# ScalarE's top-32 masks in four pieces, and row-grouped spreading products in a deformable convolution

## The diff under test

In the heads ScalarE makes each of its masks in four pieces of 784 columns, one after each copy of a piece of scores, and starts four tiles behind instead of after the last copy three tiles behind. In the deformable stage the spreading matrix is stored once per 32 rows, and one tap is spread by four products of 32 rows each, one per row group of TensorE and one per bank, instead of four products of 128 rows that are zero outside 32. VectorE's multiplication takes two pairs of images at once, and the opening product with zeros (`none`) falls away. The preparation of the next chunk keeps its order. The same spreading in the seldom used path for far offsets changes likewise.

```diff
-BEHIND = 3
+BEHIND = 4
+QUARTERS = 4
...
-            def mask(tile):
+            def mask(tile, quarter):
                 i, t = divmod(tile, NT)
                 rows = tile_rows(t)
-                act.wait_ge(found, tile + 1)
-                if mask_freed(tile):
-                    act.wait_ge(e_mm, mask_freed(tile))
-                act.activation(mask_at(tile)[0:rows, :], m.S[0:rows, slot(tile), :], ACT.Relu,
-                               bias=m.M8[0:rows, side(i), t, 31:32], scale=-1.0).then_inc(z_act, 1)
+                cols = slice(TOK // QUARTERS * quarter, TOK // QUARTERS * (quarter + 1))
+                if quarter == 0:
+                    act.wait_ge(found, tile + 1)
+                    if mask_freed(tile):
+                        act.wait_ge(e_mm, mask_freed(tile))
+                ins = act.activation(mask_at(tile)[0:rows, cols], m.S[0:rows, slot(tile), cols], ACT.Relu,
+                                     bias=m.M8[0:rows, side(i), t, 31:32], scale=-1.0)
+                if quarter == QUARTERS - 1:
+                    ins.then_inc(z_act, 1)
...
                     keep(x)
-                    if x % AP == AP - 1 and x >= AP * BEHIND and maker(x // AP - BEHIND) == "A":
-                        mask(x // AP - BEHIND)
+                    if x >= AP * BEHIND and maker(x // AP - BEHIND) == "A":
+                        mask(x // AP - BEHIND, x % AP)
...
-        g = sb("g", [128, 4, CC])
-        none = sb("none", [128, 512])
+        g = sb("g", [128, 2, PAIRS, CC])
...
-                def taps(u):
-                    c, i = divmod(u, NU)
-                    ty, tx, j = UNITS[i]
+                def taps(n):
+                    c, i = divmod(n, NTAPS)
+                    ty, tx = TAPS[i]
                     if i == 0:
                         pe.wait_ge(summed, SUMS * (c + 1))
-                    if u >= 4:
-                        pe.wait_ge(gathered, u - 3)
-                    pe.matmul(m.bank[u % 4][:, 0:CC], m.group[:, j, :], tap[:, c % 2, ty, tx, :],
-                              start=True, stop=True).then_inc(spread, 1)
-
-                def out(u):
-                    c, i = divmod(u, NU)
-                    j = UNITS[i][2]
-                    pe.wait_ge(gathered, u + 1)
-                    if c >= 1 and i < PAIRS:
-                        pe.wait_ge(added, PAIRS * (c - 1) + 2 * (i // 2) + 2)
-                    if i < PAIRS and j % 2 == 0:
-                        pe.matmul(m.bank[6 + j // 2][:, :], m.wout, none[:, :], start=True, stop=False)
-                    pe.matmul(out_bank(j), m.wout, g[:, u % 4, :], start=False,
-                              stop=(i >= NU - PAIRS and j % 2 == 1))\
-                      .then_inc(out_mm, 1)
+                    if n >= 1:
+                        pe.wait_ge(gathered, HALVES * n)
+                    for j in range(PAIRS):
+                        own = slice(32 * j, 32 * j + 32)
+                        mm = pe.matmul(m.bank[j][:, 0:CC], m.group[own, :], tap[own, c % 2, ty, tx, :],
+                                       start=True, stop=True)
+                    mm.then_inc(spread, 1)
+
+                def out(n):
+                    c, i = divmod(n, NTAPS)
+                    for j in range(PAIRS):
+                        if j % 2 == 0:
+                            pe.wait_ge(gathered, HALVES * n + j // 2 + 1)
+                            if i == 0 and c >= 1:
+                                pe.wait_ge(added, PAIRS * (c - 1) + j + 2)
+                        mm = pe.matmul(out_bank(j), m.wout, g[:, n % 2, j, :], start=(i == 0 and j % 2 == 0),
+                                       stop=(i == NTAPS - 1 and j % 2 == 1))
+                        if j % 2 == 1:
+                            mm.then_inc(out_mm, 1)
 
                 for c in range(2):
                     for r in range(R):
                         offsets(c, r)
-                for u in range(NU * NCH):
-                    c, i = divmod(u, NU)
-                    taps(u)
-                    if u >= 2:
-                        out(u - 2)
-                    if c + 2 < NCH and i >= 44 and i % 2 == 0 and (i - 44) // 2 < R:
-                        offsets(c + 2, (i - 44) // 2)
-                out(NU * NCH - 2)
-                out(NU * NCH - 1)
+                for n in range(NTAPS * NCH):
+                    c, i = divmod(n, NTAPS)
+                    taps(n)
+                    if n >= 1:
+                        out(n - 1)
+                    if c + 2 < NCH and i >= 11:
+                        for r in range(2 * (i - 11), min(2 * (i - 11) + 2, R)):
+                            offsets(c + 2, r)
+                out(NTAPS * NCH - 1)
...
-                def gather(u):
-                    c, i = divmod(u, NU)
-                    ty, tx, j = UNITS[i]
-                    dve.wait_ge(spread, u + 1)
-                    if u >= 4:
-                        dve.wait_ge(out_mm, u - 3)
-                    dve.tensor_tensor(g[:, u % 4, :].rearrange("p (h w) -> p h w", w=WID),
-                                      vp[:, j, c * CR + ty:c * CR + ty + CR, tx:tx + WID],
-                                      m.bank[u % 4][:, 0:CC].rearrange("p (h w) -> p h w", w=WID), ALU.mult)\
+                def gather(n, a):
+                    c, i = divmod(n, NTAPS)
+                    ty, tx = TAPS[i]
+                    two = slice(2 * a, 2 * a + 2)
+                    if a == 0:
+                        dve.wait_ge(spread, n + 1)
+                    if n >= 2:
+                        dve.wait_ge(out_mm, HALVES * (n - 2) + a + 1)
+                    dve.tensor_tensor(g[:, n % 2, two, :].rearrange("p j (h w) -> p j h w", w=WID),
+                                      vp[:, two, c * CR + ty:c * CR + ty + CR, tx:tx + WID],
+                                      m.AB[:, two, 0:CC].rearrange("p j (h w) -> p j h w", w=WID), ALU.mult)\
...
-                for u in range(NU * NCH):
-                    c, i = divmod(u, NU)
-                    gather(u)
+                for n in range(NTAPS * NCH):
+                    c, i = divmod(n, NTAPS)
+                    gather(n, 0)
+                    gather(n, 1)
                     if i == 1 and c >= 1:
                         finish(c - 1)
                     if c + 1 < NCH:
-                        prepare(c + 1, i)
+                        for k in range(PAIRS * i, PAIRS * i + PAIRS):
+                            prepare(c + 1, k)
...
-                    pe.matmul(m.bank[j][:, 0:CC], m.group[:, j, :], w[:, :], start=True, stop=True)\
+                    own = slice(32 * j, 32 * j + 32)
+                    pe.matmul(m.bank[j][:, 0:CC], m.group[own, :], w[own, :], start=True, stop=True)\
                       .then_inc(spread, 1)
...
-            sbc("group", [128, PAIRS, 128])
+            sbc("group", [128, 128])
...
-                    sp.dma_start(m.group[:, :, :], c_group).then_inc(loaded, 16)
-                    sp.wait_ge(loaded, 32)
+                    for j in range(PAIRS):
+                        own = slice(32 * j, 32 * j + 32)
+                        sp.dma_start(m.group[own, :], c_group[own, j, :]).then_inc(loaded, 16)
```

More of the change, by code:

```diff
@@ L487, in _ @@
                 if maker(tile) == "A":
-                    mask(tile)
+                    for quarter in range(QUARTERS):
+                        mask(tile, quarter)
             sums(len(sets) - 1)
@@ L852, in deformable @@
         R = 3 * KP
-        UNITS = [(ty, tx, j) for ty in range(5) for tx in range(5) for j in range(PAIRS)]
-        NU = len(UNITS)
+        TAPS = [(ty, tx) for ty in range(5) for tx in range(5)]
+        NTAPS, HALVES = len(TAPS), PAIRS // 2
         HATS, FARS, MASKED, SUMS = 8, 4, 6, 18
@@ L867, in _ @@
             def _(dve):
-                dve.memset(none[:, :], 0.0).then_inc(zeroed, 1)
                 dve.memset(far[:, :], 0.0).then_inc(zeroed, 1)
@@ L908, in _ @@
                     if c >= 2:
-                        pool.wait_ge(spread, NU * (c - 1))
+                        pool.wait_ge(spread, NTAPS * (c - 1))
                     pool.memset(tap[:, c % 2, :, :, :], 0.0).then_inc(zeroed, 1)
@@ L1044, in finish @@
                     for j in range(PAIRS):
-                        dve.wait_ge(out_mm, NU * c + NU - PAIRS + 2 * (j // 2) + 2)
+                        dve.wait_ge(out_mm, HALVES * (NTAPS * c + NTAPS - 1) + j // 2 + 1)
                         dve.scalar_tensor_tensor(o[:, j, :], out_bank(j), ob[:, 0:1], xr[:, j, :],
@@ L1061, in prepare @@
                             add(c, k, part - 2)
-                for i in range(NU):
+                for i in range(PAIRS * NTAPS):
                     prepare(0, i)
-                for u in range(NU * NCH):
-                    c, i = divmod(u, NU)
-                    gather(u)
+                for n in range(NTAPS * NCH):
+                    c, i = divmod(n, NTAPS)
+                    gather(n, 0)
+                    gather(n, 1)
```

(6 more changed lines are left out.)

## What the kernel has to compute

```python
# deformable convolution: bilinear samples of the value map, weighted, then projected
w00 = ((1 - lh) * (1 - lw))[..., None]
...
out = (acc * mask[..., None]).sum(axis=4)
...
# attention, in each of 2 layers, 8 images x 8 heads, 3,136 tokens, head size 8
scores = jnp.einsum('bhqd,bhkd->bhqk', q, kk) * scale
vals, idx = jax.lax.top_k(scores, k)          # k = 32
w = jax.nn.softmax(vals, axis=-1)
vg = jnp.take_along_axis(v[:, :, None, :, :], idx[..., None], axis=3)
out = jnp.einsum('bhqk,bhqkd->bhqd', w, vg)
```

## Baseline

| What | Value |
|---|---|
| median of 3 runs | 29,346.96 us (29,338.96 to 29,350.89) |
| profiled execution | 29,345.8 us, span 29,344.0 us |
| TensorE busy | 25,121.0 us (86%) |
| VectorE busy | 25,467.1 us (87%) |
| ScalarE busy | 22,890.5 us (78%) |
| GpSimd busy | 21,987.3 us (75%) |
| ScalarE's masks (L432) | 640, 1,869.8 us |
| GpSimd's masks (L234) | 2,512, 20,641.7 us |
| in the heads, 13,000 to 14,000 us | PE 884.73, DVE 907.06, ACT 872.52, POOL 886.19 us busy, granted clock 0.95 |
| in the deformable stage, 733 to 1,467 us | PE 725.06, DVE 630.62 us busy, granted clock 1.00 |

### Profiler output for the unedited kernel

The page is one execution under the profiler, slowest core; times in us unless marked ns, Lnnn a source line. Parts: engine busy times, 40 slices in busy tenths (PEclk is TensorE's granted clock), DMA queues, the critical chain, the costliest instruction groups (busy, mean ns, idle before and its releaser), DMA issues. The chain is left out here.

```text
span 29344.0 us, 609317 instructions
## 1 busy us (share of the span) xinstructions
PE 25121.0 (86%) x191144; PEld 11522.2 (39%) x191145; DVE 25467.1 (87%) x142697; ACT 22890.5 (78%) x28537; POOL 21987.3 (75%) x8074
## 2 busy tenths in 40 slices
PE   7979888988888888888858888888888888988858
PEld 5743333333333333333323333333333333333322
DVE  6869888998989998989778888898889898999875
ACT  2248888888888888888738888888888888888823
POOL 0039888988888898888718888898889888988800
PEclk8989999999999999999969999999999999999969
DMA  1010000000000000000110000000000000000011
GB/s 49 14 70 6 6 6 5 6 6 6 5 6 6 5 6 6 6 5 6 33 56 6 5 6 6 6 5 6 6 6 5 6 6 6 6 5 6 6 60 42
DMA packets 125766, 385.26 MB, mean 13 GB/s; under 512 B 24964, under 2 KB 83220, under 8 KB 110040
## 3 DMA queue, kind: packets, MB, share of 16 engines
q1 hardware_dynamic: 118968, 324.00, 3.4%
q10 hardware_dynamic: 2432, 12.85, 0.1%
HBM read 207.77 MB, written 129.00 MB: 11 GB/s over the span
## 5 line engine op out<-in xcount | busy, mean ns | idle before, releaser
L234 POOL TENSOR_SCALAR Z<-S,M 128x3136 uint8<-128x3136 f32 (+1 forms) x2512 | 20641.7, 8223 | 2861.2 <-PE banks L338 2509.6
L512 DVE MAX8 C<-S 128x8 f32<-128x112 f32 x89600 | 18942.3, 267 | 2211.7 <-ACT S L423 1588.9
L453 ACT ACTIVATE W<-banks 128x1024 f32<-128x1024 f32 (+1 forms) x9524 | 9792.2, 1029 | 1946.9 <-PE banks L338 1875.9
L423 ACT COPY S<-banks 128x896 f32<-128x896 f32 (+1 forms) x12800 | 10249.7, 820 | 1131.2 <-DVE C L512 529.3
L291 PE MATMUL banks<-K,Q 96*128 96x448 bf16 x22400 | 6484.6, 367 | 2061.8 <-ACT W L453 1375.7
L329 PE MATMUL banks<-Q,K 99*128 99x512 bf16 (+2 forms) x22550 | 6360.1, 366 | 906.8 <-ACT W L453 485.0
L374 PE MATMUL banks<-W,V 128*32 128x512 f32 (+1 forms) x45100 | 6779.5, 576 | 108.9 <-ACT W L456 78.9
L338 PE MATMUL banks<-NEG,Z 128*128 128x128 bf16 (+3 forms) x64350 | 6217.8, 222 | 0.0
L338 PEld LDWEIGHTS banks<-NEG,Z 128*128 128x128 fp8e4 (+1 forms) x64350 | 5034.2, 100 | 2027.5 <-issue 218.6
L329 PEld LDWEIGHTS banks<-Q,K 99*128 99x128 bf16 (+1 forms) x22550 | 1632.9, 99 | 5644.9 <-ACT S L423 2436.3
L338 PE MATMUL banks<-NEG,ZA 128*128 128x128 bf16 (+1 forms) x16100 | 3590.7, 223 | 0.0
(11 more groups left out here) (226 smaller groups left out, 16544.6 us busy)
## 6 DMA issues: line engine op xcount, KB each, us to landing
K<-k_parts SPq DMA_DIRECT2D x130, 147.0 KB
Q<-q_parts SPq DMA_DIRECT2D x130, 147.0 KB
q_parts<-pj_parts SPq DMA_DIRECT2D x24, 784.0 KB, 4.8
k_parts<-pj_parts SPq DMA_DIRECT2D x24, 784.0 KB, 8.2
V<-v_rows SPq DMA_DIRECT2D x130, 112.5 KB, 7.5
v_rows<-pj_vt SPq DMA_DIRECT2D x8, 1800.0 KB, 14.5
att<-OS SPq DMA_DIRECT2D x772, 18.0 KB
K<-k_parts SPq DMA_DIRECT2D x130, 98.0 KB
```

The lines of the kernel that those rows point to most:

```text
L234: pool.tensor_scalar(mask_at(tile)[0:rows, :].bitcast(U8), m.S[0:rows, slot(tile), :], m.M8[0:rows, side(i), t, 31:32], None, ALU.is_lt).t ...
L423: act.copy(m.S[0:rows, slot(tile), at:at + CW * w].rearrange("p (a n) -> p a n", a=w), m.AB[0:rows, pair(score_at[a]):pair(score_at[a]) + ...
L453: ins = act.activation(m.W[:, e % 4, 0:n_banks, :], m.AB[:, b:b + n_banks, :], ACT.Exp)
L512: ins = dve.max(m.C[0:rows, tile % 2, TOP_AT + k:RANKED:CHUNKS], m.S[0:rows, slot(tile), CHUNK * k:CHUNK * k + CHUNK])
```

## A guess before measuring

It took no engine as full in the heads, VectorE carrying most, and VectorE as nearly the limit in the deformable stage. 29,347 - 650 (heads) - 140 (deformable stage) gave about 28,550 us, range 28,100 to 29,100.

## Timing with the edit

New time over old: 0.9731, so faster.

The changed kernel took 28,558.91 us (median of four runs, 28,546.49 to 28,567.11) against 29,348.92 us before: a ratio of 0.9731, 95% interval 0.9714 to 0.9748, 790 us less.

A forecast was written before the change was run, and what follows sets the result against it.

The forecast's parts named there:

- the two terms: Heads: 650 us less from masks in four pieces; deformable stage: 140 us less from the new spreading and wider products.
- Away for less than a microsecond at a time: Heads: with four mask pieces, each behind a copy, ScalarE is away under a microsecond at a time, instead of 2.92 us.
- The price of a piece: Heads: 0.14 us fixed and 0.84 us a piece, so 0.42 us more ScalarE per mask, 11 us per 1,000.
- Comes about one tile later: Heads: the last mask piece comes about one tile later than the whole mask did; sets reading it start later still.
- the 650 that I had put on it: Heads: two thirds of 46 us VectorE idle per 1,000 us, 30, gives 780 us over 26,000 us, cut to 650.
- VectorE is nearly the limit there: Deformable stage: VectorE nearly limits, with 177.5 us idle before 1,150 products, 15 us per chunk.
- Wider products: Deformable stage: a chunk's 100 VectorE products of 384 ns become 50 of twice the width; no separate saving given.
- The forecast of 140 us: Deformable stage: of 15 us VectorE idle per chunk, about 10 us less in each of 14 chunks.
- The way to the other side: Whole kernel: other waits replace removed stalls, pieces cost 270 us, deformable stage gains nothing: 29,620 us; slower given 0.09.

## Looking back

### Why the prediction was right, and where its terms were not

**The total.** I had forecast 28,550 us, and 28,559 us were measured. That the two are so close is luck: of the two terms the heads were put 104 us too high (650 against 546 us) and the deformable stage 101 us too low (140 against 241 us), and the errors cancel.

**The main cause.** It lies in the heads: ScalarE, which copies scores for VectorE and empties the banks for TensorE, no longer goes away for a whole mask of 2.81 us. The rest is 241 us in the deformable stage, where TensorE was relieved. With each mask put back in one piece, at the new place, the kernel took 28,903 us, 344 us more, and VectorE's waits for copied scores rose from 1,184 to 1,605 us. With the four pieces side by side it took 29,416 us, though every instruction was as short as in the changed kernel. So it is the work let in between the pieces that pays.

**By which way it pays.** The prediction priced the split by VectorE's waits alone and left out TensorE's clock. In the kernel before, after one mask, TensorE stood for 2.27 us, and some 3 us later its granted clock was 0.50 (1.2 GHz instead of 2.4), before it came back to 1.00. Over the heads the mean clock was 0.94 with whole masks at the new place and 0.96 with the quarters, and the same products kept TensorE busy for 22,457 and 22,079 us: 378 us less, beside the 357 us that the split is worth. No run separates this from VectorE's waits, so their shares stay open. The clock doesn't order all the runs: halves have 0.96 too, with TensorE busy for 22,109 us, and their heads are 178 us shorter than those with quarters.

**"Away for less than a microsecond at a time", by which ScalarE was to stop holding up the others.** The direction was right, the size needed was not as small: two halves, each holding ScalarE about 1.5 us, took 28,378 us, 181 us less than four quarters. TensorE works ahead in three pairs of banks, which is a likely reason why an absence of 1.5 us is still bridged and one of 2.81 us isn't; the number of pairs itself wasn't varied.

**The price of a piece.** I estimated 0.42 us more of ScalarE per mask, from the lengths of records. From start to start a quarter took 0.85 us and a whole mask 2.81 us, so it is 4 x 0.85 - 2.81 = 0.59 us, or 378 us over 640 masks. I had drawn the fixed part from a copy out of PSUM and a mask out of SBUF, which need not share it.

**"Comes about one tile later", taken as harmless.** That later place alone was worth 189 us of the heads' 546, by the run with whole masks four tiles behind; five tiles behind gave 127 us more. This is the gain that the prediction did not contain. About 71 of the 189 us show in VectorE's wait before it copies the results of a head's checks, which fell from 91 to 20 us; why the place matters stays open. The order of the next instructions on ScalarE was tried and is not it, and TensorE's clock was 0.94 at both places. The split itself gave 357 us, about half of the 650 that I had put on it.

**"VectorE is nearly the limit there", of the deformable stage.** This step was wrong, and the stage gained 241 us instead of 140. TensorE was the limit: it was busy for 1,361 of the stage's 1,377 us, VectorE for 1,168 us, and the row that I read, VectorE's products idle until a spreading product ended, names TensorE. With products of 128 rows put back, the stage took 1,307 us against 1,136 us with row groups and 1,377 us before: 172 us belong to TensorE's relief by the row groups. Four spreading products of 32 rows in different row groups took 0.60 us until the next product, those of 128 rows 1.61 us, a factor of 2.7. The Trainium skill, "TensorE: Matmul & The Clock Gate", in "Why this matters for your kernels", says that products over 32 rows run at the same time when their operands lie in different groups of 32 partitions, and gives 3.07 for four of them at 512 columns. The trace agrees in kind, with 2.7 at 224 columns of f32. After that VectorE is nearly full, busy for 1,065 of 1,136 us; in the tap that was read it has no gap in 3.30 us. "TensorEngine Tiling (Array Packing)" in the Trainium skill warns of this under "PSUM Bottleneck": after a fourfold gain on TensorE the copy out of PSUM may be what binds next. Here VectorE, which empties the banks, does bind next, but in the tap read two thirds of its time are the preparation of the next chunk.

**Wider products, put at nothing.** The forecast of 140 us counted VectorE's idle time alone, and that did fall by 140 us, from 210 to 70 us. What the sum left at nothing, without a reason, is the work: 100 products of 384 ns a chunk became 50 of 623 ns, and VectorE spent 515.6 us on them before and 404.2 us after, 111 us less. While TensorE is full, less of this shows: with products of 128 rows put back TensorE was busy for 1,276 of 1,307 us, and 70 us of the stage's gain were left, to which the dropped product with zeros (30 us of TensorE before) belongs too.

**The way to the other side.** I had said that new waits, the price of the pieces and a stage without gain could give 29,620 us. The new wait in the stage is there: TensorE's spreading products stood 100 us for VectorE's products of the tap before. But VectorE is now the one that is nearly full, with 70 us of idle time before its products, so that it costs little. The price of the pieces is there and larger than I put it; the removed waits outweigh it.

### What to carry to other kernels

A long instruction on an engine that serves two others in turn can hold up both. Cut it, with the service between the pieces, and try the coarsest cut first: here two pieces beat four (28,378 against 28,559 us), since each cut has its price, and four pieces with nothing between them were worse than one (29,416 against 28,903 us). When a row says that an engine idles until another ends, look at the other's busy time before you price the first one's: here it was 1,361 of 1,377 us. Where a change moves two things at once, as here the cut and the place, run each alone: a side effect carried a third of the heads' gain.

### What the runs showed of the hardware

The length of a record isn't its price. VectorE's maxima read 282 ns in the profile of the changed kernel and 267 ns before, but in a run of the changed kernel with only the spreading products put back to 128 rows, so with the same code in the heads, they read 267 ns, and the heads took 25,394.6 us against 25,410.4 us. Neighbouring records overlap: a piece of mask is recorded at 965 ns and the next instruction on ScalarE starts after 0.85 us.
